# Decay products in two wide VectorE instructions instead of four, with the gate's product ahead of them

### Which function is being tuned?

```python
x = x + 0.5 * ffn(layernorm(x)); x = x + mamba(layernorm(x)); x = x + 0.5 * ffn(layernorm(x))

def mamba(x, ...):                      # cut to its core
    u = layernorm(x) @ W_in             # z, xBC, dt
    xBC = silu(causal_conv4(xBC))       # xs, Bm, Cm
    dt = softplus(dt + dt_bias)
    def step(h, (x_t, B_t, C_t, dt_t)):
        h = h * exp(dt_t * A) + einsum('bh,bhp,bn->bhpn', dt_t, x_t, B_t)
        return h, einsum('bhpn,bn->bhp', h, C_t)
    y = scan(step) + Dp * xs
    g = y * silu(z)
    return x + rmsnorm(g) @ W_out
```

### What does the change do?

Each turn multiplies `R` by `cb` in two instructions on 16 steps (128 x 1024) instead of four on 8 steps (128 x 512). Each of the two waits for two exps of ScalarE instead of one. The gate's product, which stood behind the first of four, stands ahead of the first of two; the second of two stands where the third and fourth stood. TensorE waits for a count of two a turn.

```diff
-            def decays(k, g):
-                dve.wait_ge(S("m_L"), 4 * k + g + 1)
+            def decays(k, half):
+                dve.wait_ge(S("m_L"), 4 * k + 2 * half + 2)
                 dve.wait_ge(S("m_cb"), k + 1)
-                u = by_heads(g)
-                dve.tensor_tensor(u, u, cb[k % 2][:, g * TG:(g + 1) * TG].unsqueeze(1).to_broadcast([P, NH, TG]), ALU.mult)\
+                n = 2 * TG
+                u = R[:, :].rearrange("p (h t) -> p h t", t=QT)[:, :, half * n:(half + 1) * n]
+                dve.tensor_tensor(u, u, cb[k % 2][:, half * n:(half + 1) * n].unsqueeze(1).to_broadcast([P, NH, n]), ALU.mult)\
                     .then_inc(S("m_M"), 1)
...
-                if inside(i):
-                    decays(i, 0)
                 if inside(i - 1):
                     gate(i - 1)
                 if inside(i):
-                    decays(i, 1)
+                    decays(i, 0)
                 if inside(i + 2):
                     norm(i + 2)
                     yield ("norm", i + 2)
                 if inside(i):
-                    decays(i, 2)
-                    decays(i, 3)
+                    decays(i, 1)
...
-                pe.wait_ge(S("m_M"), 4 * (k + 1))
+                pe.wait_ge(S("m_M"), 2 * (k + 1))
```

### Where does the old version spend its time?

The page is one execution under the profiler, slowest core; times in us unless marked ns, Lnnn a source line. Parts: engine busy times, 40 slices in busy tenths (PEclk is TensorE's granted clock), DMA queues, the critical chain, the costliest instruction groups (busy, mean ns, idle before and its releaser), DMA issues. The chain is left out here.

```text
span 1152.2 us, 40545 instructions
## 1 busy us (share of the span) xinstructions
PE 915.6 (79%) x14424; PEld 778.3 (68%) x14424; DVE 898.7 (78%) x2806; ACT 723.7 (63%) x1709; POOL 590.3 (51%) x668
## 2 busy tenths in 40 slices
PE   2238948998989899989999999899842599599990
PEld 1227948997867677767777777777632498599990
DVE  6999844665589989989999999999778588255785
ACT  3455624665578788878887888887542365356650
POOL 4763763567254544445444544344357557456540
PEclk9999989999999999999999999999865699799995
DMA  9944747775345666666665666565422356265977
GB/s 270 282 125 86 144 134 140 122 154 105 73 88 109 120 119 112 119 110 123 125 111 105 123 124 123 106 112 99 88 61 93 98 118 166 80 117 106 192 184 252
DMA packets 184276, 147.41 MB, mean 128 GB/s; under 512 B 103792, under 2 KB 151920, under 8 KB 183952
## 3 DMA queue, kind: packets, MB, share of 16 engines
q0 software_dynamic: 43440, 70.22, 30.4%
q1 hardware_dynamic: 134880, 69.34, 26.6%
q10 hardware_dynamic: 5760, 5.26, 1.6%
HBM read 41.35 MB, written 51.22 MB: 80 GB/s over the span
## 5 line engine op out<-in xcount | busy, mean ns | idle before, releaser
L909 PE MATMUL bank<-arena,weights 128*128 128x128 f16 x3408 | 223.4, 224 | 48.7 <-DMA arena<-disp 47.0
L909 PEld LDWEIGHTS bank<-arena,weights 128*128 x3408 | 209.2, 101 | 55.2 <-issue 52.3
L854 POOL DMA_INDIRECT ychosen<-arena,didx x142 | 149.5, 1053 | 169.7 <-issue 108.1
L922 PE MATMUL bank<-weights,arena 128*128 x1704 | 212.3, 276 | 5.0 <-DVE arena L1027 4.9
L1022 DVE TENSOR_TENSOR arena<-arena 128x512 f32<-128x512 f32 x142 | 98.3, 692 | 145.8 <-ACT arena L961 141.0
L961 ACT ACTIVATE arena<-bank 128x512 f32<-128x512 f32 x142 | 84.7, 596 | 180.6 <-PE bank L909 153.9
L922 PEld LDWEIGHTS bank<-weights,arena 128*128 128x128 f16 x1704 | 162.7, 99 | 23.9 <-issue 5.9
L744 POOL DMA_INDIRECT disp<-lake,sloti x128 | 133.2, 1040 | 46.5 <-issue 37.1
L1188 DVE SCALAR_TENSOR_TENSOR lake<-lake,vec 128x128 f32<-128x128 f32 x480 | 128.8, 348 | 0.0
L1337 POOL DMA_DIRECT2D lake<-turned_y x32 | 28.0, 876 | 189.2 <-DMA turned_y<-lake 189.2
L1027 DVE TENSOR_TENSOR arena<-arena 128x512 f16<-128x512 f32 x142 | 98.3, 692 | 4.9
(11 more groups left out here) (193 smaller groups left out, 1999.9 us busy)
## 6 DMA issues: line engine op xcount, KB each, us to landing
arena<-in_w SPq DMA_DIRECT2D x16, 512.0 KB, 8.8
yg<-ychosen SPq DMA_DIRECT2D x32, 256.0 KB, 2.8
X<-yg POOLq DMA_DIRECT2D x64, 128.0 KB, 3.7
arena<-lake SPq DMA_DIRECT2D x128, 64.0 KB, 3.3
lake<-lake POOLq DMA_DIRECT2D x32, 256.0 KB, 4.1
turned_y<-lake SPq DMA_DIRECT2D x128, 64.0 KB, 1.8
lake<-turned_y POOLq DMA_DIRECT2D x32, 256.0 KB, 4.1
lake<-ychosen SPq DMA_DIRECT2D x32, 256.0 KB, 4.8
```

The lines of the kernel that those rows point to most:

```text
L854: pool.indirect_dma_start(ychosen, bass.IndirectOffsetOnAxis(ap=didx[:, place:place + 1], axis=0), ysb[n % YB][:, :], None).then_inc(S(f"y ...
L909: mm = pe.matmul(o, chunk(where, 2 * ("hl".index(w) * WN + c * HID + m * P), P), v, start=c == 0 and n_ == 0, stop=c == KD - 1 and n_ == 2)
L922: mm = pe.matmul(down_ps(n), x, chunk(where, 2 * ((2 + "hl".index(w)) * WN + c * D), D), start=c == 0 and n_ == 0, stop=c == KH - 1 and n_ ...
```

### How fast was the old version?

| what | value |
|---|---|
| median of 3 runs | 1147.01 us (1145.87 to 1149.17) |
| the profiled execution | 1153.91 us, span 1152.2 us |
| PE busy | 915.6 us (79%) |
| DVE (VectorE) busy | 898.7 us (78%) |
| ACT (ScalarE) busy | 723.7 us (63%) |
| POOL (GpSimd) busy | 590.3 us (51%) |
| L1250, the decay products | 128 of 128x512, 84.8 us, 685 ns each |
| L1436, the exps into R | 128 of 128x512, 71.1 us, 596 ns each |
| L1257, the gate's product | 32 of 128x512, first 347.7 us, last 848.6 us |

### What happened to the run time?

The edit cost 0.93% of the run time.

| | kernel before | changed kernel |
|---|---|---|
| median, run side by side, 10 runs each | 1149.13 us (1145.87 to 1151.73) | 1160.25 us (1156.14 to 1163.34) |
| ratio to before, 95% interval | | 1.0093 [1.0074, 1.0113] |
| the profiled execution's span | 1152.2 us | 1151.9 us |
| first to last L1217 (one a turn, 31 turns) | 328.0 to 824.7: 496.7 us | 325.5 to 826.5: 501.0 us |
| median turn, L1217 to L1217 | 16.01 us | 16.16 us |

L1217 is a VectorE instruction that runs once a turn, so the row of its first and last start gives the length of the stretch of turns. The profiled execution of the changed kernel happened to be shorter than all of its timed ones (1153.62 us), and that of the kernel before longer than all of its own (1153.91 us), so the two spans do not show the difference; the stretch of turns does, with 4.3 us.

What follows compares the result with a forecast made beforehand. VectorE was taken to bound about two turns of three, TensorE's and the DMAs' loop the rest. Terms -1.6 + 3 + 0.8 gave +2.2 us, taken as +0.5: 1147.5 us, 8 times in 10 between 1140 and 1156.

Steps and rivals of the forecast that it cites:

- no change: Whole kernel: time stays the same, chance 0.40, against 0.27 for faster and 0.33 for slower.
- VectorE as the limit in two turns of three: State-space block, 32 turns: VectorE limits about two turns of three, TensorE's and the DMAs' loop the rest.
- The saving of the merge: Products in each turn: two merges save 0.04 us each, 0.08 us a turn, 1.6 us in 20 turns.
- The gate's product meets its DMA earlier: Gate's product, 0.60 us earlier: half the turns wait for its DMA, 5 lose 0.6 us, 3 us in all.
- The normalisation's wait "stays and may eat half of the saving": Normalisation behind GpSimd's power: path ahead 0.60 + 1.16 us instead of three times 0.60, wait stays, costing 0.8 us.
- its sum of +2.2 us: Whole kernel: -1.6 + 3 + 0.8 = +2.2 us, taken as +0.5 as TensorE limits some waiting turns anyway.
- its three terms: State-space turns: merges -1.6 us, the gate's DMA wait +3 us, the normalisation's wait +0.8 us.
- a wait of 0.3 us in every turn: State-space turns: opposed to the faster case of 1142 us, a 0.3 us wait every turn gives 1156 us.

Runs made afterwards that it cites:

- second set: The changed kernel, unedited, timed again beside 15 runs of the kernel before (1151.41 us): 1160.04 us, ratio 1.0075 [1.0055, 1.0094].
- second profile of the changed kernel: Another profiled execution of the unedited changed kernel: span 1159.8 us, 7.6 us over the kernel before; stretch of turns 503.9 us.

### Why was the prediction wrong?

The forecast was no change: 1147.5 us, 8 times in 10 between 1140 and 1156. Measured was 1160.25 us beside 1149.13 for the kernel before, 0.93% slower (0.75% in a second set). The forecast started from a median of 1147.01 us for the kernel before, so 2.1 us of the miss are its start.

**The main cause.** A small GpSimd power (128x2 elements), whose result VectorE's normalisation needs, is held up by VectorE's instructions with two SBUF inputs, and when it is held it ends some 0.55 us after one of them ends. Not held, it takes 1.37 us in most turns. With products of 128x512 it was in most turns done about when the second narrow product, the last instruction ahead of the normalisation, was done. With one product of 128x1024 in that place, the power is held to that product's end and has 0.55 us still to go. So VectorE stands idle for 0.6 us in 26 of 32 turns: 15.6 us instead of 3.9. Two kernels that keep the wide products and the gate's new place take that wait away. With the normalisation put behind both wide products the wait was 0.6 us and the kernel took 0.9988 [0.9963, 1.0012] of the time before, though the power was as long as in the changed kernel. With the factor `cb` in PSUM, so that the wide product has one SBUF input, the wait was 2.3 us and the ratio 0.9979 [0.9961, 0.9997]. Each gives the whole loss back.

**VectorE as the limit in two turns of three: roughly borne out.** The wait for the power grew by 11.7 us and that for the DMA by 2.7 us, and the cheaper products gave back 5 us, so VectorE's work and waits, without that for the tanh, grew by 9.4 us. Its slack before the tanh took 5.0 us of this, and 4.3 us reached the profiled stretch of turns, about half. In the second profile of the changed kernel the slack took 3.0 us, and the stretch was 7.2 us over the one before, some three quarters. The timed runs lost 11.1 us, and 8.6 us in the second set; one profile of the kernel before is too little to say what the rest is. Turns under 15.9 us fell from 14 of 31 to 3, and 20 of 31 now took 16.08 to 16.21 us, while those above 16.22 us were 9 before and 8 after. So the new idle time lengthened the short turns and left the long ones as they were.

**The saving of the merge, estimated at 0.04 us each, 1.6 us in all: too small.** Two narrow products in a row hold VectorE from 606.99 to the next instruction at 608.20, 1.21 us; a wide one from 607.05 to 608.18, 1.13 us. That is 0.08 us each, 0.16 us a turn, 5 us in all, seen only where nothing else waits.

**The gate's product meets its DMA earlier, +3 us: about right in size.** Its wait rose from 0.9 to 3.6 us. The forecast had half of the turns waiting, 5 of them without slack; the changed kernel's profile has 5 waits, so that the size came out is partly luck. With the gate ahead and the products still narrow it was 5.7 us in 9 turns, and the kernel 0.31% slower [0.15, 0.48], 3.6 us. So the move costs something. An estimate from these, 3.6 us less the 5 us of the merge, is 1.4 us or 0.12% under the kernel before; the kernel with the normalisation behind both products, where both act and the wait does not, measured 0.9988 [0.9963, 1.0012]. What the earlier gate could bring is limited by TensorE, which needs the gate's result next: in a turn of the changed kernel that result is there at 604.84, but TensorE's z projection (604.58 + 1.96) lasts until 606.54.

**The normalisation's wait "stays and may eat half of the saving", 0.8 us: the step that failed.** It set the 1.76 us of VectorE work ahead of the normalisation against 1.80 us before, and took the power's length, 1.27 us in its row, as it was. At that length the claim would have held: in the changed kernel's turn the power began at 604.75 and would have ended at 606.02, 0.04 us after the wide product. It took 1.81 us. That it could be held stood in the kernel before: its lengths in other turns, 1.73, 1.80 and 1.95 us, end 0.54 to 0.55 us after a narrow product. The wait grew by 11.7 us, where the forecast had 0.8. The forecast also took +0.5 instead of its sum of +2.2 us, for turns that TensorE limits, which two of its three terms had left out already. The forecast named a wait of 0.3 us in every turn as a case at its upper end, 1156 us; it was 0.6 us in most turns.

The Trainium skill, page "SBUF — State Buffer", section "Who interferes with whom", says that a VectorE instruction with two SBUF inputs contends with a GpSimd instruction that reads SBUF, as its second input comes through a shared read interface. The trace agrees: with the second input in PSUM the power's median length fell from 1.88 to 1.37 us at the same widths and order. The section "SBUF: two separate sides" of that page says that whoever starts first has the shared pair for the whole instruction, and the other waits. By the starts in the trace this did not come out in one case: with the gate's product back behind the first wide one and the factor in PSUM, so that only the gate's product has two SBUF inputs, the power began at 606.98, 0.54 us ahead of the gate's product at 607.52, and still ended 0.55 us after that one's end. Whether the rule fails there, or the recorded start of a power is earlier than the moment at which it takes the interface, no run here decides.

### What carries over to other kernels?

Merging instructions on a full engine saves a small fixed part each (0.08 us here), but it also removes the gaps and the short covering work that a neighbour engine's small instruction relied on. Before merging VectorE instructions with two SBUF inputs, look at what GpSimd does at the same time and who waits for it: compare that instruction's length from turn to turn, and if it varies and its longer ones end at a fixed distance from the end of a VectorE instruction, it is held there. Then put the consumer one instruction later, or the second input in PSUM.

### What did the hardware show unexpectedly?

- A GpSimd power on 128x2 elements takes 1.37 us in most turns where nothing holds it (0.73 us ahead of the turns) and 1.88 us behind a wide product. When it is held, its end lies 0.53 to 0.58 us after the end of a VectorE instruction with two SBUF inputs, whether that is 0.68 us long (608.20 to 608.75) or 1.22 us (605.98 to 606.56).
- It can be held by a VectorE instruction that began after it: one that began 0.54 us after the power (606.98, 607.52) and one that began 0.61 us after it (444.22, 444.83) did, one that began 0.98 us after it (555.50, 556.48) did not. An estimate of the moment that counts, 1.37 us less the 0.55 us that follow a hold, is 0.8 us after the power's start. VectorE shows no delay in return: the products start 0.60 us apart with and without a power under way.
- Reading the factor from PSUM instead of SBUF costs the f32 product nothing: 1.22 us in both.
